# Later batches: probabilities, x and context split in SBUF and turned by DMA instead of on TensorE

## The chip, the core and the metric

The kernel runs on one core of a Trainium2 chip. The metric is the device time of one execution in microseconds (us), given as the median of several runs. Engine names are those of the profile: PE is TensorE (PEld its weight loads), DVE is VectorE, ACT is ScalarE, POOL is GpSimd, and SP is the queue that issues most DMAs.

## What is computed

A gated cross-attention block, then a mixture-of-experts block, over 64 batches of 128 rows with 256 columns:

```
x = x + tanh(g_xattn) * attention(layernorm(x), ctx, ctx)      # 16 heads of 16, rotary, softmax
x = x + tanh(g_ffn)   * ffn(layernorm(x), router, w1, w2, w3)
# attention: q, k, v = proj; w = softmax(q k^T * scale); out = (w v) Wo
# ffn: router -> softmax over the 512 rows of a group, per expert the 64 best rows
#      expert_out = (silu(rows @ w1) * (rows @ w2)) @ w3, weighted, added back to its rows
```

16 experts with a hidden size of 512; weights in float32. The kernel works with float16 pairs: each float32 operand is split in a high and a low half (HI, LO), and a product is three float16 matmuls (`three_pass`: HI.HI, HI.LO, LO.HI).

## The kernel before, in words

**Stages.** The first 16 batches run attention alone. From then on attention and experts are woven: the experts run in 128 units `u`, four steps `f` each, and every two units carry one batch of attention, `t = START + u // 2` with `START = 16`. So a batch has eight steps, `s = 4 * (u % 2) + f`, 0 to 7. In the first 16 units the expert weights are also loaded and split; later units reload the split halves from DRAM. After batch 63 the last 32 units run without attention.

**One step on PE** is written out by hand: `up_gate` (six matmuls with 512 columns), `up_value` (six), `down` of the unit before (twelve with 256 columns), `gather` for a later group (two), and between them the attention pieces of that step. The order of each engine is fixed in its own loop over `u` and `f`; nothing is reordered at run time. An instruction that waits holds everything behind it on its engine.

**Probabilities.** For each batch and each of four head groups `c`: `scores` (PE), `minima` (DVE), `exps` (ACT writes float32 `Pr` in SBUF), `turn_p` (PE transposes `Pr` against `ident`, four matmuls, into a PSUM bank), `p_high` (ACT casts that bank to `PT` HI), `p_low` (DVE subtracts: bank minus HI gives `PT` LO), `weigh_v` (PE, twelve small matmuls `V,PT`). After all four, `divide` and `att_out` (DVE) give `att`, `att_high` (ACT) and `att_low` (POOL) split it, and a DMA turns it (`turn_att`).

**x and context.** `norm_x` (ACT) writes `xn`; `turn_x` (PE) transposes `xn` and `c_in` against `ident`, four matmuls, `x_high` (ACT) and `x_low` (DVE) split them into `xT`. `project_qk` and `project_v` read `xT`; `bias_qk` (DVE) reads the bank of `project_qk`.

**One shared bank.** In the woven stage `turn_x`, the router's two matmuls (`route_1`, `route_2`), `project_qk`, `project_v` and `project_out` all write bank `M_ps`. `m_free(t, use)` lets each wait until the reader of the one before it in a fixed list (x, logits, o, qk, r2, r1, v, routing) is done. So `route_2` (step 4) waits for `bias_qk`, and `project_v` (step 6) waits for `route_act` (ACT, the pair `r_t`, `r_z`).

**Also on DVE**: `weighted` (`Y<-bank,slots`) frees the bank of `down`; `slots_of` reads `select`'s result from the same bank, `gate` and `gated` finish a step, and `picks` (`pick<-POS,iota`) makes the one-hot matrix that `gather` reads, one of four per unit at `f == 0`.

**On SP**, in order per batch: three weight reloads, `load_ctx`, `turn_h`, `load_res`, `store`, three reloads, `turn_att`, `load_x`, `turn_qk` (three turns by DMA).

Of the kernel before, what the change touches and what calls it, by code (L numbers as in the profile page):

```python
# [49 lines left out]
def flamingo_kernel(nc, io):  # L50
# [14 lines left out]
    with ctx:  # L65
# [103 lines left out]
        split = [nc.dram_tensor(f"w{i + 1}_split", [E, P, 2, D * F // P], F16).ap() for i in range(3)]  # L169
        pick = sb("pick", [P, 2, TILES, QE, 2, TOP], F16)  # L170
# [21 lines left out]
        def PT_bank(n, c):  # L192
            return banks[1] if n >= START or c % 2 == 0 or (n, c) == (START - 1, 3) else banks[5]

# [39 lines left out]
        s_xT_lo = sem("xT_lo")  # L234
        s_qk_ps = sem("qk_ps")
# [28 lines left out]
        s_p_lo = sem("p_lo")  # L264
        s_pv = sem("pv")
# [95 lines left out]
        def _(sp):  # L361
# [36 lines left out]
            def load_ctx(n):  # L398
                if has(n):
                    need(sp, s_xT_ps, n - 1)  # L400
                    need(sp, s_c_in_done, 16 * n)
                    sp.dma_start(c_in[:, n % 2, :], io["ctx"][n]).then_inc(s_c_in_done, 16)
# [48 lines left out]

            for t in range(FIRST, START):
# [12 lines left out]
                turn_h(t - 3)  # L465
                load_res(t - 1)
                store(t - 2)
                turn_att(t - 1)
                load_x(t + 6)
                turn_qk(t + 2)  # L470
                if t == 2:
                    for m in range(2):
                        keep_split(m, 0)
                        load(m, 1)

            for u in range(0, UNITS, 2):
# [17 lines left out]
                turn_att(t - 1)  # L494
# [3 lines left out]
                if u < E:  # L498
                    next_weights(1, u + 2)
                turn_qk(t + 2)  # L500
            sp.wait_ge(s_x1_out, 16 * NB)

        @block.gpsimd
        def _(pool):
# [155 lines left out]
            for u in range(UNITS):  # L660
                for f in range(FC):
# [19 lines left out]
                    if s == 5:  # L681
                        att_low(t - 1)
                    if s == 6:
                        rstd(t)
                    if s == 7:
# [9 lines left out]
        def _(pe):  # L695
# [13 lines left out]
            def m_free(t, use):  # L709
# [3 lines left out]
                while n >= START:  # L713
                    while at >= 0:
                        g, k = routed(n)
                        if order[at] == "x" and has(n + 3):
# [38 lines left out]
            def turn_p(n, c):  # L755
                if not has(n):
# [8 lines left out]
            def weigh_v(n, c):  # L765
# [6 lines left out]
                pe.wait_ge(s_p_lo, g + 1)  # L772
# [6 lines left out]
            def turn_x(n):  # L779
                if not has(n):  # L780
# [16 lines left out]
            def project_qk(n):  # L797
                if not has(n):
                    return
                pe.wait_ge(s_xT_lo, n + 1)  # L800
# [184 lines left out]
            for u in range(UNITS):  # L985
                q, i, t = u // QE, u % QE, START + u // 2
                for f in range(FC):
# [17 lines left out]
                    if s == 1 and k == 0:  # L1005
                        turn_logits(g, t)
                    if s == 2:
                        weigh_v(t - 1, 3)
                        project_out(t - 2)
                    if s == 3:  # L1010
                        project_qk(t + 3)
# [14 lines left out]
                    if s == 0:  # L1026
# [17 lines left out]
        def _(act):  # L1044
# [20 lines left out]
            def exps(n, c):  # L1065
                if has(n):
                    g = 4 * n + c
                    act.wait_ge(s_min_done, g + 1)
                    need(act, s_p_T, g - 1)
# [5 lines left out]
            def p_high(n, c):  # L1075
                if has(n):
# [5 lines left out]
            def x_high(n):  # L1082
                if has(n):
# [10 lines left out]
            def norm_x(n):  # L1094
                if has(n):
                    act.wait_ge(s_ln1_shift, n + 1)
                    act.wait_ge(s_x_in_done, 16 * (n + 1))
                    need(act, s_xT_ps, n)
# [105 lines left out]
            for u in range(UNITS):  # L1204
                q, i, t = u // QE, u % QE, START + u // 2
                for f in range(FC):
# [16 lines left out]
                    if s == 0:  # L1223
                        exps(t, 0)
                        x_high(t + 3)
                    if s == 1:
                        p_high(t - 1, 3)
# [4 lines left out]
                    if s == 3:  # L1232
                        p_high(t, 0)
                    if s == 4:
                        exps(t, 2)
                        att_high(t - 1)
                    if s == 5:
                        p_high(t, 1)
# [9 lines left out]
                    if s == 7:  # L1248
                        p_high(t, 2)
# [4 lines left out]
        def _(dve):  # L1254
# [17 lines left out]
            def p_low(n, c):  # L1272
                if has(n):
# [25 lines left out]
            def x_low(n):  # L1299
                if has(n):  # L1300
# [236 lines left out]
            for u in range(UNITS):  # L1537
                q, i, t = u // QE, u % QE, START + u // 2
                for f in range(FC):
# [4 lines left out]
                    if s == 0:  # L1544
                        p_low(t - 1, 2)
                    if s == 4:
                        p_low(t, 0)
                    if f == 0 and u:
                        slots_of(u - 1)
                    if s == 1:  # L1550
                        x_low(t + 3)
                        x_stats(t + 5)
                    if s == 2:
                        p_low(t - 1, 3)
# [10 lines left out]
                    if s == 6:  # L1565
                        p_low(t, 1)
# [4 lines left out]
                    if f == 0 and q + 1 < NQ:  # L1571
                        picks(q + 1, i)
# [18 lines left out]
                    gated(u, f)  # L1591
                    if f == 0 and u < E:
# [58 lines left out]
```

## Time and profile before

| | |
|---|---|
| median of 3 runs | 2747.76 us (2747.74 to 2750.92) |
| profiled execution, its own time | 2750.3 us |
| its span in the profile | 2748.5 us |
| PE busy | 2651.5 us, 96% |
| POOL busy | 2035.0 us, 74% |
| DVE busy | 1807.5 us, 66% |
| ACT busy | 1559.5 us, 57% |
| DMA queues: SP's, POOL's | 44.7%, 21.4% of 16 engines |

Busy shares are means over stages. The stage that the change touches (batches 24 to 63) lies at about 568 to 2198 us of the span; a batch takes 40.6 us there. Matmuls are pipelined: what one costs on PE is read from the start of its group to the start of the next, not from its duration.

### The profile page before, as it was taken

The page shows a single profiled execution, that of the slowest core. Times are in us where ns is not written, and L with a number is a line of the kernel's source. Part 1 is how long each engine was busy: PE and PEld are TensorE (multiplying, and loading weights), DVE is VectorE, ACT ScalarE, POOL GpSimd, SP SyncE. Part 2 cuts the span into 40 slices and gives each one's busy share as a digit, 9 for nine tenths or more (in the row PEclk, how much of TensorE's full clock was granted, in tenths as well). Part 3 has the DMA queues.
Part 4 walks back from the last instruction along what each step waited for, and adds up shares of the span by engine and source line. Part 5 has one row for each costly group of instructions (what it writes and reads, how often), then busy time and mean ns, then how long its engine had stood idle before and what let it go on. Part 6 is the DMA issues. An engine that isn't in the chain of part 4 may idle for free. (4 is left out here: it accounts for less than half of the span.)

```text
span 2748.5 us, 62403 instructions
## 1 busy us (share of the span) xinstructions
PE 2651.5 (96%) x21424; PEld 1794.3 (65%) x21424; DVE 1807.5 (66%) x3629; ACT 1559.5 (57%) x3610; POOL 2035.0 (74%) x1994
## 2 busy tenths in 40 slices
PE   6778999999999999999999999999999999999997
PEld 4665666666666666666666666666666666666664
DVE  5787889866676666766666666766667555544543
ACT  5787676665555565555555555555555544444442
POOL 5776887877777777777777777787777677676666
PEclk9999999999999999999999999999999999999999
DMA  5776897866666766766766766776666565555554
GB/s 134 165 138 154 206 226 201 208 147 140 149 144 132 158 143 125 160 141 129 154 141 128 154 143 133 152 142 136 148 136 140 125 132 132 131 133 125 124 125 89
DMA packets 458679, 400.32 MB, mean 146 GB/s; under 512 B 292480, under 2 KB 401024, under 8 KB 458368
## 3 DMA queue, kind: packets, MB, share of 16 engines
q1 hardware_dynamic: 384640, 329.18, 44.7%
q0 software_dynamic: 73728, 67.14, 21.4%
q8 instruction: 176, 2.88, 0.4%
q14 instruction: 135, 1.11, 0.1%
HBM read 228.43 MB, written 100.66 MB: 120 GB/s over the span
## 5 line engine op out<-in xcount | busy, mean ns | idle before, releaser
L45 PE MATMUL bank<-X,W 128*128 128x512 f16 x6144 | 1456.5, 379 | 3.1 <-DVE sg L1459 1.6
L633 POOL TENSOR_TENSOR U<-sg,U 128x512 f16<-128x512 f32 x512 | 615.1, 1201 | 440.6 <-ACT U L1046 440.0
L45 PEld LDWEIGHTS bank<-X,W 128*128 128x128 f16 x6144 | 582.8, 98 | 546.9 <-DVE sg L1459 4.3
L644 POOL DMA_INDIRECT out_dram<-Y,slot_row x512 | 805.2, 1573 | 170.7 <-issue 84.4
L45 PE MATMUL bank<-W,U 128*128 128x256 f16 x6144 | 754.2, 273 | 2.3 <-DVE Y L1437 1.7
L1452 DVE SCALAR_TENSOR_TENSOR sg<-sg,bank 128x512 f32<-128x512 f32 x512 | 351.4, 686 | 507.4 <-ACT sg L1160 506.9
L45 PEld LDWEIGHTS bank<-W,U 128*128 128x128 f16 x6144 | 594.5, 98 | 109.6 <-DVE Y L1437 2.6
L1046 ACT ACTIVATE U<-sg 128x512 f16<-128x512 f32 x512 | 323.1, 631 | 599.0 <-DVE sg L1459 598.6
L1160 ACT ACTIVATE sg<-bank 128x512 f32<-128x512 f32 x512 | 305.1, 596 | 285.5 <-PE bank L45 282.4
L1046 ACT ACTIVATE X<-bank 128x512 f16<-128x512 f32 (+1 forms) x513 | 301.2, 593 | 220.0 <-PE bank L889 215.7
L1437 DVE TENSOR_SCALAR Y<-bank,slots 128x256 f32<-128x256 f32 x512 | 246.0, 480 | 268.3 <-PE bank L45 267.3
L1459 DVE SCALAR_TENSOR_TENSOR sg<-bank,sg 128x512 f32<-128x512 f32 x512 | 350.0, 684 | 17.7 <-PE bank L45 0.2
L1071 ACT ACTIVATE Pr<-bank,mn 128x128 f32<-128x128 f32 x1024 | 290.9, 374 | 14.1 <-DVE mn L1269 13.7
L889 PE MATMUL bank<-pick,H 128*128 128x256 f16 x1024 | 195.1, 273 | 7.1 <-DVE pick L1426 5.6
L45 PE MATMUL bank<-WT,xT 128*128 128x256 f16 x1152 | 154.2, 282 | 26.2 <-DVE V L1256 15.4
L1269 DVE TENSOR_REDUCE mn<-bank 128x4 f32<-128x512 f32 x256 | 174.5, 682 | 5.6 <-PE bank L751 5.5
L1276 DVE TENSOR_TENSOR PT<-bank,PT 128x512 f16<-128x512 f32 x256 | 173.4, 677 | 3.5 <-ACT PT L1046 2.0
L762 PE MATMUL bank<-ident,Pr 128*128 128x128 f32 x1024 | 161.1, 281 | 0.8 <-ACT Pr L1071 0.8
L1046 ACT ACTIVATE PT<-bank 128x512 f16<-128x512 f32 x256 | 153.0, 597 | 2.9 <-PE bank L762 2.9
L45 PEld LDWEIGHTS bank<-V,PT 128*128 128x128 f16 x3072 | 111.6, 96 | 61.2 <-DVE PT L1276 26.1
L45 PEld LDWEIGHTS bank<-WT,xT 128*128 128x128 f16 x1152 | 110.0, 101 | 55.0 <-DVE V L1256 17.2
L1426 DVE TENSOR_TENSOR pick<-POS,iota 128x512 f16<-128x512 f16 x128 | 139.4, 1091 | 0.0
(123 smaller groups left out, 2653.0 us busy)
## 6 DMA issues: line engine op xcount, KB each, us to landing
W<-w_split SPq DMA_DIRECT2D x336, 512.0 KB, 5.6
w_raw<-in_w_dram SPq DMA_DIRECT2D x48, 512.0 KB, 5.6
w_split<-W SPq DMA_DIRECT2D x48, 512.0 KB, 3.5
x_in<-in_x_dram SPq DMA_DIRECT2D x64, 128.0 KB, 2.3
c_in<-in_ctx_dram SPq DMA_DIRECT2D x64, 128.0 KB
x_res<-in_x_dram SPq DMA_DIRECT2D x64, 128.0 KB
out_dram<-x SPq DMA_DIRECT2D x64, 128.0 KB, 1.9
out_dram<-Y,slot_row POOLq DMA_INDIRECT x512, 3.9
```

The costliest lines, as they stand in the source:

```text
L45: mm = eng.matmul(out, stationary(a, k), moving(b, k), start=(first and n == 0), stop=(last and n == len(todo) - 1), skip_group_check=True)
L633: pool.tensor_tensor(U[:, u % 2, LO, f, :], sg[:, f % 2, :], U[:, u % 2, HI, f, :], ALU.subtract).then_inc(s_u_lo, 1)
L644: pool.indirect_dma_start(out=out_rows, out_offset=bass.IndirectOffsetOnAxis(ap=slot_row[:, u % 2, t:t + 1], axis=0), in_=Y[:, t, :], in_o ...
L889: mm = pe.matmul(dst[:, 256 * k:256 * (k + 1)], H[:, n % RING, half, k * P:(k + 1) * P], pick[:, q % 2, b // 2, :, b % 2, :], start=True, ...
L1046: return act.activation(out, in_, ACT.Copy, scale=scale)
L1071: a = act.activation(Pr[:, c % 2, h, :], S_bank(n, c)[:, h * P:(h + 1) * P], ACT.Exp, bias=mn[:, c % 2, h:h + 1], scale=-1.0)
L1160: act.activation(sg[:, f % 2, :], G_ps[:, :], ACT.Tanh, scale=0.5 / W_UP).then_inc(s_th_done, 1)
L1269: dve.tensor_reduce(mn[:, c % 2, :], S_bank(n, c)[:, :].rearrange("p (h k) -> p h k", h=4), AX_X, ALU.min).then_inc(s_min_done, 1)
L1276: dve.tensor_tensor(PT[:, c % 2, LO, :, :], PT_bank(n, c)[:, :].rearrange("p (h q) -> p h q", h=4), PT[:, c % 2, HI, :, :], ALU.subtract). ...
L1437: dve.tensor_scalar(Y[:, t, :], Y_ps[:, 0:D], slots[:, u % 2, t, 0:1], None, ALU.mult).then_inc(s_y_sb, 1)
L1452: dve.scalar_tensor_tensor(out=sg[:, f % 2, :], in0=sg[:, f % 2, :], scalar=1.0, in1=G_ps[:, :], op0=ALU.add, op1=ALU.mult).then_inc(s_gat ...
L1459: dve.scalar_tensor_tensor(out=sg[:, f % 2, :], in0=V_ps[:, :], scalar=0.5 / (W_UP * W_UP), in1=sg[:, f % 2, :], op0=ALU.mult, op1=ALU.mul ...
```

## The change

From batch 24 on (`DMA_FROM`) the probabilities, and from batch 28 on (`X_FROM`) x and context, are no longer turned on PE. ACT and DVE split `Pr`, or `xn` and `c_in`, in SBUF into `PS` and `XS` (which reuse the buffers of the raw weights, free by then; the order prints them as `w_raw`), and a DMA on SP's queue turns both halves, 128 x 1024, into `PT` and `xT`. Everything around it is placed anew: `p_high` and `p_low` come one piece earlier, `weigh_v` one step later (two pieces behind `up_value` of another step), `divide` and `att_out` go from step 3 to step 4, `att_high` to step 5, `att_low` to step 6, x is split at steps 6 and 7 of the batch before. For all units, three of four `picks` are made after step 2 of the unit before their use. The diff's core:

```
+        DMA_FROM = START + E // 2
+        def by_dma(n):
+            return n >= DMA_FROM
+        X_FROM = START + E // 2 + 4
+        def x_by_dma(n):
+            return n >= X_FROM
...
+            def turn_probabilities(n, c):
+                if has(n) and by_dma(n):
+                    sp.wait_ge(s_ps_lo, turned(n, c) + 1)
+                    sp.wait_ge(s_pv, 4 * n + c - 1)
+                    need(sp, s_pT_in, 16 * turned(n, c))
+                    sp.dma_start_transpose(PT[:, c % 2, :, :, :].rearrange("p a h q -> p (a h) q"),
...
+            def turn_inputs(n):
+                if has(n) and x_by_dma(n):
+                    sp.wait_ge(s_xs_lo, n - X_FROM + 1)
...
@@ SP, per batch
+                turn_probabilities(t - 1, 3)
                 if u >= E:
                     for m in (2, 0, 1):
                         next_weights(m, u if m == 2 else u + 1)
...
+                turn_probabilities(t, 0)
                 store(t - 2)
+                turn_probabilities(t, 1)
                 next_weights(2, u + 1)
...
+                turn_probabilities(t, 2)
+                if by_dma(t - 1):
+                    turn_att(t - 1)
                 turn_qk(t + 2)
+                turn_inputs(t + 4)
@@ PE
             def turn_p(n, c):
-                if not has(n):
+                if not has(n) or by_dma(n):
                     return
...
             def turn_x(n):
-                if not has(n):
+                if not has(n) or x_by_dma(n):
                     return
...
+                    if s == 1 and by_dma(t - 1):
+                        weigh_v(t - 1, 2)
...
                     if s == 3:
+                        if by_dma(t - 1):
+                            weigh_v(t - 1, 3)
                         project_qk(t + 3)
                     if s == 4:
-                        weigh_v(t, 0)
+                        if not by_dma(t):
+                            weigh_v(t, 0)
                         route_2(t - 4)
                     if s == 5:
+                        if by_dma(t):
+                            weigh_v(t, 0)
                         route_1(t - 3)
                     if s == 6:
+                        if not by_dma(t):
+                            weigh_v(t, 1)
+                        project_v(t + 2)
+                    if s == 7 and by_dma(t):
                         weigh_v(t, 1)
-                        project_v(t + 2)
@@ ACT
+                if has(n) and by_dma(n):
+                    high(PS[:, c % 2, HI, :, :], Pr[:, c % 2, :, :]).then_inc(s_ps_hi, 1)
...
+                    high(XS[:, n % 2, HI, 0:K, :], xn[:, :])
+                    high(XS[:, n % 2, HI, K:2 * K, :], c_in[:, n % 2, :]).then_inc(s_xs_hi, 1)
...
                     if s == 6:
+                        if x_by_dma(t + 4):
+                            x_high(t + 4)
                         route_act(t - 3)
@@ DVE
+                    dve.tensor_tensor(PS[:, c % 2, LO, :, :], Pr[:, c % 2, :, :], PS[:, c % 2, HI, :, :],
+                                      ALU.subtract).then_inc(s_ps_lo, 1)
...
                     if s == 3:
                         add_att(t - 2)
+                    if s == (4 if by_dma(t - 1) else 3):
                         divide(t - 1)
                         att_out(t - 1)
                     if s == 4:
                         bias_qk(t + 3)
...
                     gated(u, f)
+                    if s == 7 and x_by_dma(t + 4):
+                        x_low(t + 4)
+                    if f == 2 and i + 1 < QE and q + 1 < NQ:
+                        picks(q + 1, i + 1)
```

Three places, all in batch 46. First PE at step 4, from `up_gate` (the first `X,W`) over `select` (`AUX,pick`), `up_value` and `route_2` (`rw,aT`) to `gather` (`pick,H`), before and then after:

```order
L45 MATMUL bank<-X,W 128x512 x6
L930 MATMUL bank<-AUX,pick 128x12 x4
L45 MATMUL bank<-X,W 128x512 x6
L45 MATMUL bank<-V,PT 128x17 x12
L45 MATMUL bank<-rw,aT 128x16 x3
L45 MATMUL bank<-W,U 128x256 x12
L762 MATMUL bank<-ident,Pr 128x128 x4
L889 MATMUL bank<-pick,H 128x256 x2
```

```order
L45 MATMUL bank<-X,W 128x512 x6
L993 MATMUL bank<-AUX,pick 128x12 x4
L45 MATMUL bank<-X,W 128x512 x6
L45 MATMUL bank<-rw,aT 128x16 x3
L45 MATMUL bank<-W,U 128x256 x12
L952 MATMUL bank<-pick,H 128x256 x2
```

`weigh_v` (`V,PT`) no longer stands between `up_value` and `route_2`, and `turn_p` is gone. DVE at the same place, steps 3 and 4, from `weighted` (`Y`) over `bias_qk` (`qk`) to `gate` (`sg<-sg,bank`), before and then after:

```order
L1437 TENSOR_SCALAR Y<-bank,slots 128x256
L1323 SCALAR_TENSOR_TENSOR x<-bank,x_scale,x_res 128x256
L1308 RECIPROCAL den<-bank 128x16
L1314 SCALAR_TENSOR_TENSOR att<-bank,den 128x256
L1452 SCALAR_TENSOR_TENSOR sg<-sg,bank 128x512
L1269 TENSOR_REDUCE mn<-bank 128x4
L1459 SCALAR_TENSOR_TENSOR sg<-bank,sg 128x512
L1437 TENSOR_SCALAR Y<-bank,slots 128x256
L1276 TENSOR_TENSOR PT<-bank,PT 128x512
L1445 TENSOR_REDUCE slots<-bank 64x8 x2
L1352 SCALAR_TENSOR_TENSOR qk<-bank,bqk 128x512
L1452 SCALAR_TENSOR_TENSOR sg<-sg,bank 128x512
```

```order
L1551 TENSOR_SCALAR Y<-bank,slots 128x256
L1437 SCALAR_TENSOR_TENSOR x<-bank,x_scale,x_res 128x256
L1566 SCALAR_TENSOR_TENSOR sg<-sg,bank 128x512
L1372 TENSOR_REDUCE mn<-bank 128x4
L1573 SCALAR_TENSOR_TENSOR sg<-bank,sg 128x512
L1551 TENSOR_SCALAR Y<-bank,slots 128x256
L1378 TENSOR_TENSOR w_raw<-Pr,w_raw 128x512
L1559 TENSOR_REDUCE slots<-bank 64x8 x2
L1422 RECIPROCAL den<-bank 128x16
L1428 SCALAR_TENSOR_TENSOR att<-bank,den 128x256
L1466 SCALAR_TENSOR_TENSOR qk<-bank,bqk 128x512
L1566 SCALAR_TENSOR_TENSOR sg<-sg,bank 128x512
```

`divide` and `att_out` (`den`, `att`) moved from before step 3's `gate` to just ahead of `bias_qk`. Second place: ACT at step 6, from `gate_tanh` (`sg<-bank`) to `exps` (`Pr`), before and then after:

```order
L1160 ACTIVATE sg<-bank 128x512
L1062 ACTIVATE r_t<-bank 128x128
L1063 ACTIVATE r_z<-bank 128x128
L1071 ACTIVATE Pr<-bank,mn 128x128 x4
L1046 ACTIVATE U<-sg 128x512
```

```order
L1254 ACTIVATE sg<-bank 128x512
L1120 ACTIVATE w_raw<-xn 128x256
L1120 ACTIVATE w_raw<-c_in 128x256
L1136 ACTIVATE r_t<-bank 128x128
L1137 ACTIVATE r_z<-bank 128x128
L1148 ACTIVATE Pr<-bank,mn 128x128 x4
```

The two passes of `x_high` now stand between `gate_tanh` and `route_act`. Third place: SP's queue from `turn_qk` on, over the first three reloads (`W<-w_split`), to the second three, before and then after:

```order
L447 DMA_TRANSPOSE QT<-QS 128x8x128
L450 DMA_TRANSPOSE KT<-KS 128x8x128 x2
L386 DMA W<-w_split 128x2048 x3
L402 DMA c_in<-in_ctx_dram 128x256
L409 DMA_TRANSPOSE hT<-H 128x4x128
L417 DMA x_res<-in_x_dram 128x256
L423 DMA out_dram<-x 128x256
L386 DMA W<-w_split 128x2048 x3
```

```order
L476 DMA_TRANSPOSE QT<-QS 128x8x128
L479 DMA_TRANSPOSE KT<-KS 128x8x128 x2
L495 DMA_TRANSPOSE xT<-w_raw 128x8x128
L486 DMA_TRANSPOSE PT<-w_raw 128x8x128
L412 DMA W<-w_split 128x2048 x3
L431 DMA c_in<-in_ctx_dram 128x256
L438 DMA_TRANSPOSE hT<-H 128x4x128
L446 DMA x_res<-in_x_dram 128x256
L486 DMA_TRANSPOSE PT<-w_raw 128x8x128
L452 DMA out_dram<-x 128x256
L486 DMA_TRANSPOSE PT<-w_raw 128x8x128
L412 DMA W<-w_split 128x2048 x3
```

Two more turns stand ahead of the first three reloads, and two more (with their waits) between those and the second three.

## Rows read from the trace of the kernel before

**Rows 1.** Windows, us: busy of PE, PEld, DVE, ACT, POOL; PEclk, DMA, GB/s
```profile
30.00:37.00 7.00, 3.77 (x28) 2.86 (x26) 2.59 (x5) 2.53 (x6) 4.97 (x8) 1.00 0.73 150
300.00:420.00 120.00, 117.89 (x953) 79.77 (x952) 104.52 (x167) 82.39 (x176) 98.24 (x88) 1.00 0.91 219
568.00:2198.00 1630.00, 1624.71 (x13323) 1104.72 (x13321) 1076.85 (x2215) 934.90 (x2208) 1245.31 (x1215) 1.00 0.67 142
```

**Rows 2.** Waits of PE in 568 to 2198: us in total, times, longest
```profile
PE bank L889 <- DVE pick L1426: 2.5, 3, 1.1
PE bank L45 <- ACT r_z L1063: 1.0, 5, 0.2
```

**Rows 3.** Timeline of PE in batch 46: start, duration, line, tiles, count
```profile
1483.13 0.60 PE L762 MATMUL bank<-ident,Pr 128*128 128x128 f32 x4
1483.57 0.38 PE L889 MATMUL bank<-pick,H 128*128 128x256 f16 x2
...
1492.13 0.45 PE L45 MATMUL bank<-V,PT 128*128 128x17 f16 x12
1492.43 0.22 PE L45 MATMUL bank<-rw,aT 128*128 128x16 f16 x3
...
1501.77 0.45 PE L45 MATMUL bank<-V,PT 128*128 128x17 f16 x12
1502.08 0.81 PE L45 MATMUL bank<-WT,xT 128*128 128x256 f16 x6
...
1510.33 0.25 PE L930 MATMUL bank<-AUX,pick 128*128 128x12 bf16 x4
```

**Rows 4.** Timeline of DVE in batch 46, and the start of 47
```profile
1484.13 0.25 DVE L1308 RECIPROCAL den<-bank 128x16 f32<-128x16 f32 x1
1484.41 0.42 DVE L1314 SCALAR_TENSOR_TENSOR att<-bank,den 128x256 f32<-128x256 f32 x1
...
1489.82 0.68 DVE L1276 TENSOR_TENSOR PT<-bank,PT 128x512 f16<-128x512 f32 x1
1491.02 0.38 DVE L1445 TENSOR_REDUCE slots<-bank 64x8 f32<-64x24 f32 x2 [0.52 <-PE bank L930]
1491.42 0.69 DVE L1352 SCALAR_TENSOR_TENSOR qk<-bank,bqk 128x512 f32<-128x512 f32 x1
1492.03 0.68 DVE L1452 SCALAR_TENSOR_TENSOR sg<-sg,bank 128x512 f32<-128x512 f32 x1
...
1509.28 0.47 DVE L1437 TENSOR_SCALAR Y<-bank,slots 128x256 f32<-128x256 f32 x1
```

**Rows 5.** Timeline of ACT in batch 46, steps 5 and 6
```profile
1498.16 0.72 ACT L1046 ACTIVATE KS<-rot_a 128x256 f16<-128x256 f32 x2
...
1500.68 0.60 ACT L1160 ACTIVATE sg<-bank 128x512 f32<-128x512 f32 x1 [0.70 <-PE bank L45]
1501.17 0.27 ACT L1062 ACTIVATE r_t<-bank 128x128 f32<-128x128 f32 x1
1501.33 0.28 ACT L1063 ACTIVATE r_z<-bank 128x128 f32<-128x128 f32 x1
```

**Rows 6.** Timeline of all engines at step 6 of batch 17
```profile
306.72 1.07 ACT L1046 ACTIVATE W<-w_raw 128x1024 f16<-128x1024 f32 x1
...
307.82 0.30 ACT L1063 ACTIVATE r_z<-bank 128x128 f32<-128x128 f32 x1
...
308.18 0.83 PE L45 MATMUL bank<-WT,xT 128*128 128x256 f16 x6 [0.43 <-ACT r_z L1063]
```

**Rows 7.** By tile, `att` and `pick`: duration in ns, min/median/max
```profile
L598 POOL TENSOR_TENSOR att<-att x64: 665/1238/2260, 55.0 to 2222.8; 128x256 f16<-128x256 f32 x64
...
L1426 DVE TENSOR_TENSOR pick<-POS,iota x128: 679/924/3016, 226.3 to 2651.4; 128x512 f16<-128x512 f16 x128
```

**Rows 8.** Timeline of all engines: a reload's issue, and the `up_gate` that needs it
```profile
1512.58 1.54 SPq L386 DMA_DIRECT2D W<-w_split  x3
...
1530.09 1.46 PE L45 MATMUL bank<-X,W 128*128 128x512 f16 x6
```

More of the change, by code:

```diff
@@ L399, in load_ctx @@
                 if has(n):
-                    need(sp, s_xT_ps, n - 1)
+                    if x_by_dma(n - 2):
+                        sp.wait_ge(s_xs_lo, n - 1 - X_FROM)
+                    else:
+                        need(sp, s_xT_ps, n - 1)
                     need(sp, s_c_in_done, 16 * n)
@@ L493, in _ @@
                     next_weights(1, u + 2)
-                turn_att(t - 1)
+                if not by_dma(t - 1):
+                    turn_att(t - 1)
                 if u < E:
@@ L680, in _ @@
                         rotate_sum(t + 2)
-                    if s == 5:
+                    if s == 5 and not by_dma(t - 1):
                         att_low(t - 1)
@@ L715, in m_free @@
                         g, k = routed(n)
-                        if order[at] == "x" and has(n + 3):
+                        if order[at] == "x" and has(n + 3) and not x_by_dma(n + 3):
                             pe.wait_ge(s_xT_lo, n + 4)
@@ L771, in weigh_v @@
                     need(pe, s_att_sb, n)
-                pe.wait_ge(s_p_lo, g + 1)
+                if by_dma(n):
+                    pe.wait_ge(s_pT_in, 16 * (turned(n, c) + 1))
+                else:
+                    pe.wait_ge(s_p_lo, g + 1)
                 for hh in range(4):
@@ L1025, in _ @@
                         down(u - 1, f)
-                    if s == 0:
+                    if s == 0 and not by_dma(t - 1):
                         weigh_v(t - 1, 2)
@@ L1068, in exps @@
                     act.wait_ge(s_min_done, g + 1)
-                    need(act, s_p_T, g - 1)
+                    if by_dma(n) and turned(n, c) > 1:
+                        act.wait_ge(s_ps_lo, turned(n, c) - 1)
+                    else:
+                        need(act, s_p_T, g - 1)
                     for h in range(4):
@@ L1075, in p_high @@
             def p_high(n, c):
-                if has(n):
+                if has(n) and by_dma(n):
+                    if turned(n, c) == 0:
+                        act.wait_ge(w_lo[0], E)
+                    need(act, s_pT_in, 16 * (turned(n, c) - 1))
+                    act.wait_ge(s_exp_done, 4 * n + c + 1)
+                    high(PS[:, c % 2, HI, :, :], Pr[:, c % 2, :, :]).then_inc(s_ps_hi, 1)
+                elif has(n):
                     g = 4 * n + c
@@ L1082, in x_high @@
             def x_high(n):
-                if has(n):
+                if has(n) and x_by_dma(n):
+                    if n == X_FROM:
+                        act.wait_ge(w_lo[1], E)
+                    need(act, s_xT_in, 16 * (n - 1 - X_FROM))
+                    act.wait_ge(s_xn_ready, n + 1)
+                    act.wait_ge(s_c_in_done, 16 * (n + 1))
+                    high(XS[:, n % 2, HI, 0:K, :], xn[:, :])
+                    high(XS[:, n % 2, HI, K:2 * K, :], c_in[:, n % 2, :]).then_inc(s_xs_hi, 1)
+                elif has(n):
                     act.wait_ge(s_xT_ps, n + 1)
@@ L1272, in p_low @@
             def p_low(n, c):
-                if has(n):
+                if has(n) and by_dma(n):
+                    dve.wait_ge(s_ps_hi, turned(n, c) + 1)
+                    dve.tensor_tensor(PS[:, c % 2, LO, :, :], Pr[:, c % 2, :, :], PS[:, c % 2, HI, :, :],
+                                      ALU.subtract).then_inc(s_ps_lo, 1)
+                elif has(n):
                     g = 4 * n + c
@@ L1550, in _ @@
                     if s == 1:
-                        x_low(t + 3)
+                        if not x_by_dma(t + 3):
+                            x_low(t + 3)
                         x_stats(t + 5)
                     if s == 2:
-                        p_low(t - 1, 3)
+                        if not by_dma(t - 1):
+                            p_low(t - 1, 3)
+                        if by_dma(t):
+                            p_low(t, 0)
                         x_moments(t + 5)
@@ L1565, in _ @@
                     if s == 6:
-                        p_low(t, 1)
+                        p_low(t, 2 if by_dma(t) else 1)
                     if s == 2 and g is not None and k == 0:
@@ L1570, in _ @@
                     gate(u, f)
-                    if f == 0 and q + 1 < NQ:
-                        picks(q + 1, i)
+                    if f == 0 and i == 0 and q + 1 < NQ:
+                        picks(q + 1, 0)
                     if s == 0:
```

67 lines of the change are left out of this document (55 added, 12 removed).

## Prediction

> **What bounds the kernel now.** I read the windows first. In 568 to 2198 us, where batches 24 to 63 run, PE is busy for 1624.71 of 1630 us at a granted clock of 1.00; DVE has 66%, ACT 57%, POOL 76% and the DMA engines 67% [rows 1]. Then the waits of PE there: nothing but single us in total, 2.5 on `pick` and 1.0 on `r_z` [rows 2]. So PE issues matmuls without a gap: a batch takes 1630 / 40 = 40.75 us because its matmuls take that long. Whatever leaves PE is gained in full, and whatever makes PE wait is lost in full. Third, the timeline of one batch on all engines, for two things: what a group costs PE (start to the start of the next), and how close behind PE the engines run that it waits for. The margins are thin: `route_2` starts at 1492.43, and the DVE pass that it needs ended at 1491.42 + 0.69 = 1492.11 [rows 3, 4]; `project_v` starts at 1502.08, and its `r_z` ended at 1501.61 [rows 3, 5]. The reader should see that in both places it is `weigh_v` that fills the time until the other engine is ready.
>
> **What is removed.** `turn_p` holds PE from 1483.13 to 1483.57, 0.44 us [rows 3]. Four per batch, 40 batches: 40 x 4 x 0.44 = 70.4 us. `turn_x` is four matmuls of the same form, taken at the same 0.44, for batches 28 to 63: 36 x 0.44 = 15.8 us. Together 86.2 us. `weigh_v` is moved, not removed, and costs the same 0.31 wherever it stands.
>
> **New wait at step 4.** `route_2` writes the shared bank and so waits for `bias_qk`. DVE's order there is `slots_of`, then now `divide` and `att_out`, then `bias_qk`. `slots_of` can't start earlier, since it waits for `select` on PE (0.52 idle ahead of it at 1491.02). From 1491.42 on: `divide` holds DVE 0.28 (1484.13 to 1484.41), `att_out` lasts 0.42 of which about 0.08 overlap the next pass (`bias_qk` lasts 0.69, and the next one starts 0.61 later), so 0.34; `bias_qk` then starts at 1492.04 and ends at 1492.73 [rows 4]. From the end of a pass to PE's start it is 0.06: 307.82 + 0.30 = 308.12 to 308.18 [rows 6]. So `route_2` could start at 1492.79. PE is ready for it at 1492.13, where `weigh_v` started, because that has gone to step 5 [rows 3]. A stall of 0.66 us, and behind it in PE's queue stands `down`, so nothing fills it. From batch 25 to 63 that is 39 x 0.66 = 25.7 us. Bounds: 0.04 if `divide` were somehow hidden (1492.11 + 0.06 against 1492.13), 0.96 if `p_low` is late by 0.8, more than its cover of 0.5.
>
> **New wait at step 6.** `project_v` waits for `route_act`, and two `x_high` passes are now ahead of that on ACT. Two Copy passes of 128x256 lasted 0.72 together at 1498.16; with the overlap that `gate_tanh` shows (lasts 0.60, next start 0.49 later) they hold ACT for 0.61. `r_z` then ends at 1501.61 + 0.61 = 1502.22, PE starts at 1502.28 and is ready at 1501.77, `weigh_v` having gone to step 7 [rows 3, 5, 6]. A stall of 0.51 us, 36 times (steps that split x of batches 28 to 63): 18.4 us. The trace has this stall already: in batch 17 one cast of weights, 1.07 us, stands in the same place on ACT, and PE idled 0.43 us for `r_z` although `weigh_v` was still ahead [rows 6].
>
> **Edits with cover.** `x_low` adds two DVE passes ahead of `weighted` at step 0, on whose end `select` waits. The nearest row is `att_out`, 0.42 for 128x256, so 0.7 to 0.84. The cover: `weighted` ended at 1509.75 and `select` started at 1510.33, 0.58, and `weigh_v` at step 7 moves PE back by 0.31: 0.89 [rows 3, 4]. It just fits; I take 0.1 us a batch, 36 x 0.1 = 3.6, and 0 to 0.5 as its bounds. `p_low` at step 4 had 0.5 us of idle time behind it, and takes the 0.68 of the row from PSUM, or as much as 1.2 [rows 4]. The earlier picks take away at most the 2.5 us of [rows 2]; I count these. `att_low` moves from step 5 to 6 on POOL: POOL is idle for a quarter of the stage, and who needs it is `turn_att`, whose result is used one batch later.
>
> **The DMAs.** Each turn of 128x1024 goes into SP's queue. In 30 to 37 us there are three such turns and two small loads, and the DMA engines are busy for 0.73 x 7 = 5.1 us [rows 1]: at most 1.70 us a turn. A batch now has 0.67 x 40.75 = 27.3 us of DMA; five turns more give 35.8 of about 39.7 us, or 0.90. That is no more than 300 to 420 us show, 0.91, where PE was still busy for 117.89 of 120 us [rows 1]. Their latency is covered by steps: pieces are split at steps 2, 4, 6 and 0 and used at 5, 7, 1 and 3, three steps or some 15 us later, x at step 7 for step 3. On SP two turns with their waits now stand ahead of each set of reloads. A reload's issue ended at 1514.12 and its first user started at 1530.09 [rows 8], 16 us, against at most 2 x 1.70 us of transfers and as much issue time. I count nothing, and at most a few us.
>
> **Sum.** 86.2 - 25.7 - 18.4 - 3.6 + 2.5 = 41.0 us less. The profiled execution took 2750.3 us, so 2709.3; the median of the runs lies 2.5 below it, so 2706.8, said as 2707. A batch would take 40.75 - 1.0 = 39.7 us.
>
> **A rule against it.** The POOL pass `att` lasts 0.665 us at least, 1.24 in the median and 2.26 at most, for one shape; DVE's `pick` 0.68, 0.92 and 3.02 [rows 7]: passes on these two engines stretch, and both read two tensors in SBUF. `p_low` and `x_low` become such passes, which from PSUM they were not. The Trainium skill (SBUF — State Buffer, Who interferes with whom) says that a DVE instruction with two SBUF inputs contends with a GpSimd instruction that reads SBUF; by that rule the stretch above is the shared interface, and the trace agrees in the spread of [rows 7].
>
> The Trainium skill (VectorE: DVE Perf Modes, The three transpose paths) gives 1309 ns for a 128x128 block turned by DMA against 390 ns on TensorE. If the eight blocks of a turn added up, an estimate of 10.5 us a turn, the DMA alone would need some 80 us a batch; the trace disagrees, as three turns fit in the seven us of [rows 1].
>
> **Rivals.** (1) *Contention*: the two `x_low` passes at step 7 and `p_low` at step 0 and 4 stretch as `pick` does, by 0.24 in the median to 0.5. At step 0, two `x_low` passes outgrow the cover: 2 x 0.24 gives some 0.4 us more a batch, 2 x 0.5 gives 0.9; 36 x 0.4 = 14 and 36 x 0.9 = 32, so 2721 to 2739. For it: POOL is busy 76% of the time. Against it: at 1509 to 1510 POOL waits for ACT in this batch. Chance 0.20. (2) *No new waits*: the two stalls don't come, since the engines have slack that I don't see: 86.2 + 2.5 = 88.7 less, 2659. Against it stand the orders of both engines and [rows 6]. Chance 0.10. (3) *Slower*: DMA becomes the bound. It decides where a turn costs more than (40.75 - 27.3) / 5 = 2.7 us; at 3.0 us the batch takes 27.3 + 15.0 = 42.3 us, 1.55 more, x 40 = 62, so 2810. Against it: 1.70 at most in [rows 1], though there hardly anything else was moving. Chance 0.06. (4) *Nothing*: PE is not the bound, the transposes were free: 2748. Against it, 1624.71 of 1630 busy and no waits [rows 1, 2]. Chance 0.03. My forecast has the rest, 0.61.
>
> **How the numbers follow.** 2707 is the likeliest; by itself it covers about 2693 to 2719, the two stalls a quarter smaller or larger. The range is 2672 to 2738: below, one stall missing (2681 or 2688) and part of rival 2; above, all but the last of rival 1. Left out: most of rival 2, rivals 3 and 4, a little of rival 1, some 0.2. A change within 0.2%, about what a measurement can tell from none, is 2742 to 2753. Faster: the forecast, rival 2 and most of rival 1, 0.61 + 0.10 + 0.17 = 0.88. Same: rival 4 and the end of rival 1, 0.05. Slower: rival 3 and a stall that I have not seen, 0.07.
>
> **What would show it.** In the changed kernel's waits, PE should wait for `qk` (DVE) some 39 times, 26 us in total, and for `r_z` (ACT) 36 times, 18 us, each time of one size; almost never for `pick`, and never for the DMA into `PT` or `xT`. The window 568 on should show a DMA share of 0.80 to 0.90 and a clock of 1.00. Waits of `select` for `Y`, or `p_low` above 0.9 us, would speak for rival 1; PE waiting for a DMA or for the reloaded `W` for rival 3; a batch of 38.5 us for rival 2. I am wrong if PE's waits lie at another step than 4 and 6, or if PE is no longer the engine that sets the pace.

## The result, and the profile after

The changed kernel takes 2728.69 us in the median (2727.03 to 2729.86), the kernel before 2747.94 beside it: a ratio of 0.9927, with a 95% interval of 0.9915 to 0.9939. It is 19.3 us faster, where 41 were forecast: the right direction and inside the range, at less than half the size. The profiled execution took 2727.03 us, its span is 2725.2.

The window of the changed stage, with the columns of [rows 1], then PE's waits there (us in total, times, longest), beside [rows 2]:

```profile
568.00:2180.00 1612.00, 1563.82 (x12520) 1007.38 (x12518) 1202.26 (x2248) 945.50 (x2239) 1295.65 (x1214) 1.00 0.85 175
```

```profile
PE bank L45 <- DVE qk L1466: 27.5, 36, 1.1
PE bank L45 <- ACT r_z L1137: 12.2, 36, 0.3
PE bank L993 <- DVE Y L1551: 1.8, 5, 0.6
```

The clock is 1.00 as before, the DMA share 0.85 and no wait names `PT`, `xT` or `W`: the DMAs do what was hoped. PE, idle for 5 of 1630 us before, now idles for 48 of 1612. The two waits of the forecast are there, 36 times each. (The forecast had 39 for `qk`; but `bias_qk` works for the batch three ahead, so the last three batches have none.) But a wait in this list begins where the last matmul's modelled end lies, some 0.16 us after PE could start the next group, so the list shows less than what is lost. The lost time I read from start to start instead. Here is PE in batch 42, at steps 0, 4 and 6 (start, duration, line, tiles, count, idle before it):

```profile
1292.57 1.46 PE L45 MATMUL bank<-X,W 128*128 128x512 f16 x6
1294.07 0.26 PE L993 MATMUL bank<-AUX,pick 128*128 128x12 bf16 x4
1294.18 1.46 PE L45 MATMUL bank<-X,W 128*128 128x512 f16 x6
1295.79 1.47 PE L45 MATMUL bank<-W,U 128*128 128x256 f16 x12 [0.15 <-issue]
...
1314.39 1.45 PE L45 MATMUL bank<-X,W 128*128 128x512 f16 x6
1316.76 0.22 PE L45 MATMUL bank<-rw,aT 128*128 128x16 f16 x3 [0.92 <-DVE qk L1466]
1317.00 1.47 PE L45 MATMUL bank<-W,U 128*128 128x256 f16 x12
...
1324.80 1.46 PE L45 MATMUL bank<-X,W 128*128 128x512 f16 x6
1326.60 0.83 PE L45 MATMUL bank<-WT,xT 128*128 128x256 f16 x6 [0.34 <-ACT r_z L1137]
```

A group of six with 512 columns costs 1.29 to 1.30 when nothing is in the way. At step 0 `select` starts 0.20 late (1.50 after the group) and `down` 0.32 late (1.61); at step 4 `route_2` starts 1.08 late (2.37), and `down` 0.24 after it; at step 6 `project_v` is 0.50 late (1.80). In the kernel before `down` started 0.08 after `route_2`, in batch 46:

```profile
1492.43 0.22 PE L45 MATMUL bank<-rw,aT 128*128 128x16 f16 x3
1492.51 1.47 PE L45 MATMUL bank<-W,U 128*128 128x256 f16 x12
```

The same for 36 batches between 650 and 2090 us, in us lost per batch. Worked out from the timelines: the time from the first `up_gate` matmul of a step to that of the next, mean over the batches, less the median of the same step in `e6_all` below, where PE hardly waits. The last column is the sum over all eight steps; steps not shown lose less than 0.08 each. Other choices of the 36 batches move single entries by up to 0.07 and the sums by up to 0.13. For `e7_no_x` the 0.44 of `turn_x` at step 0 are taken off.

| kernel | step 0 | step 4 | step 6 | all |
|---|---|---|---|---|
| forecast for the changed kernel | 0.10 | 0.66 | 0.51 | 1.27 |
| changed kernel | 0.56 | 1.07 | 0.50 | 2.08 |
| e1_plow_psum | 0.20 | 0.91 | 0.49 | 1.61 |
| e2_bias_first | 0.57 | 0.53 | 0.49 | 1.59 |
| e3_xhigh_later | 0.59 | 1.06 | 0.00 | 1.65 |
| e5_plow_late | 0.21 | 0.90 | 0.49 | 1.71 |
| e7_no_x | 0.00 | 0.93 | 0.01 | 0.94 |
| e9_rest | 0.67 | 0.53 | 0.01 | 1.15 |
| e11_xlow_front | 0.00 | 0.97 | 0.49 | 1.49 |
| e12_all_but_plow | 0.02 | 0.24 | 0.00 | 0.31 |

What the engines do that PE waits for, DVE first (batch 42 again, before steps 0 and 4), then ACT before step 6:

```profile
1291.59 0.77 DVE L1457 TENSOR_SCALAR h<-x,ln_mv,ln_rs 128x256 f32<-128x256 f32 x1
1292.27 0.68 DVE L1573 SCALAR_TENSOR_TENSOR sg<-bank,sg 128x512 f32<-128x512 f32 x1
1292.88 0.41 DVE L1409 TENSOR_TENSOR w_raw<-xn,w_raw 128x256 f16<-128x256 f32 x1
1293.21 0.41 DVE L1411 TENSOR_TENSOR w_raw<-c_in,w_raw 128x256 f16<-128x256 f32 x1
1293.54 0.47 DVE L1551 TENSOR_SCALAR Y<-bank,slots 128x256 f32<-128x256 f32 x1
1293.94 1.46 DVE L1378 TENSOR_TENSOR w_raw<-Pr,w_raw 128x512 f16<-128x512 f32 x1
1295.32 0.37 DVE L1559 TENSOR_REDUCE slots<-bank 64x8 f32<-64x24 f32 x2
...
1313.37 1.61 DVE L1378 TENSOR_TENSOR w_raw<-Pr,w_raw 128x512 f16<-128x512 f32 x1
1314.90 0.37 DVE L1559 TENSOR_REDUCE slots<-bank 64x8 f32<-64x24 f32 x2
1315.30 0.26 DVE L1422 RECIPROCAL den<-bank 128x16 f32<-128x16 f32 x1
1315.59 0.42 DVE L1428 SCALAR_TENSOR_TENSOR att<-bank,den 128x256 f32<-128x256 f32 x1
1315.93 0.68 DVE L1466 SCALAR_TENSOR_TENSOR qk<-bank,bqk 128x512 f32<-128x512 f32 x1
```

```profile
1325.49 0.41 ACT L1120 ACTIVATE w_raw<-xn 128x256 f16<-128x256 f32 x1
1325.80 0.41 ACT L1120 ACTIVATE w_raw<-c_in 128x256 f16<-128x256 f32 x1
1326.11 0.27 ACT L1136 ACTIVATE r_t<-bank 128x128 f32<-128x128 f32 x1
1326.26 0.28 ACT L1137 ACTIVATE r_z<-bank 128x128 f32<-128x128 f32 x1
```

The four chains end at PE's late starts: `Y` at 1294.01 (`select` 1294.07), `slots_of` at 1295.69 (`down` 1295.79), `bias_qk` at 1316.61 (`route_2` 1316.76), `r_z` at 1326.54 (`project_v` 1326.60). In the second and the third stand passes of `p_low` of 1.46 and 1.61 us where [rows 4] had 0.68. The groups on the profile's page say the same of all of them (us busy, mean ns; before, `p_low` took 0.68 [rows 4] and `pick` 1.09 in the mean); behind them `norm_h` from 568 to 2120 us, after and before:

```profile
L1378 DVE TENSOR_TENSOR w_raw<-Pr,w_raw 128x512 f16<-128x512 f32 x160 | 197.1, 1232 | 0.0
...
L1540 DVE TENSOR_TENSOR pick<-POS,iota 128x512 f16<-128x512 f16 x128 | 186.2, 1457 | 0.0
```

```profile
L1457 DVE TENSOR_SCALAR h<-x,ln_mv,ln_rs 128x256 f32<-128x256 f32 x38 | 25.3, 666 | 0.0
L1343 DVE TENSOR_SCALAR h<-x,ln_mv,ln_rs 128x256 f32<-128x256 f32 x39 | 17.4, 446 | 0.0
```

### The profile page after: what moved, and what is told of

The parts are those of the page before. It is cut to its first block and busy times, and to the rows that moved or that the text cites. A ratio compares the mean times of both kernels' runs of the same rounds, so it can differ in the third digit from the quotient of the medians.

```text
span 2725.2 us, 61102 instructions
## 1 busy us (share of the span) xinstructions
PE 2586.1 (95%) x20640; PEld 1693.2 (62%) x20640; DVE 1925.3 (71%) x3665; ACT 1574.7 (58%) x3646; POOL 2089.7 (77%) x1994
## 5 line engine op out<-in xcount | busy, mean ns | idle before, releaser
L699 POOL DMA_INDIRECT out_dram<-Y,slot_row x512 | 831.7, 1624 | 173.9 <-issue 85.7
L688 POOL TENSOR_TENSOR U<-sg,U 128x512 f16<-128x512 f32 x512 | 653.5, 1276 | 366.4 <-ACT U L1120 363.5
L45 PEld LDWEIGHTS bank<-W,U 128*128 128x128 f16 x6144 | 587.0, 98 | 120.5 <-issue 22.6
L1378 DVE TENSOR_TENSOR w_raw<-Pr,w_raw 128x512 f16<-128x512 f32 x160 | 197.1, 1232 | 0.0
L1540 DVE TENSOR_TENSOR pick<-POS,iota 128x512 f16<-128x512 f16 x128 | 186.2, 1457 | 0.0
L45 PE MATMUL bank<-V,PT 128*128 128x17 f16 x3072 | 115.9, 171 | 16.0 <-DVE PT L1383 14.9
L626 POOL TENSOR_TENSOR rot_b<-qk,rope 128x256 f32<-128x256 f32 x128 | 117.8, 1156 | 0.0
```

What stands on the lines that cost most here:

```text
L45: mm = eng.matmul(out, stationary(a, k), moving(b, k), start=(first and n == 0), stop=(last and n == len(todo) - 1), skip_group_check=True)
L688: pool.tensor_tensor(U[:, u % 2, LO, f, :], sg[:, f % 2, :], U[:, u % 2, HI, f, :], ALU.subtract).then_inc(s_u_lo, 1)
L699: pool.indirect_dma_start(out=out_rows, out_offset=bass.IndirectOffsetOnAxis(ap=slot_row[:, u % 2, t:t + 1], axis=0), in_=Y[:, t, :], in_o ...
L1378: dve.tensor_tensor(PS[:, c % 2, LO, :, :], Pr[:, c % 2, :, :], PS[:, c % 2, HI, :, :], ALU.subtract).then_inc(s_ps_lo, 1)
L1540: dve.tensor_tensor(pick[:, q % 2, b2, :, :, :], pos.rearrange("p b i -> p i b").unsqueeze(3).broadcast_to([P, QE, 2, TOP]), iota[:, :].un ...
```

## The experiments

My theory after the result: the removed transposes are gained in full, and what is lost is what stands ahead, on DVE and ACT, of the three passes that PE waits for. Rivals: the DMA traffic (0.67 to 0.85) slows everything; `p_low` beside POOL is the whole loss; or the transposes were worth less than 86 us.

**Is it the stretched p_low?** `e1_plow_psum` lets its first input come from an idle PSUM bank (so what it subtracts from is not `Pr`), `e5_plow_late` leaves it in SBUF and moves it at steps 0 and 4 behind `gated`:

```
-  dve.tensor_tensor(PS[:, c % 2, LO, :, :], Pr[:, c % 2, :, :], PS[:, c % 2, HI, :, :], ...
+  dve.tensor_tensor(PS[:, c % 2, LO, :, :], banks[1][:, :].rearrange(...), PS[:, c % 2, HI, :, :], ...
```

```
-                    if s == 0:
-                        p_low(t - 1, 3 if by_dma(t - 1) else 2)
-                    if s == 4:
-                        p_low(t, 1 if by_dma(t) else 0)
...
                     gated(u, f)
+                    if s == 0 and by_dma(t - 1):
+                        p_low(t - 1, 3)
+                    if s == 4 and by_dma(t):
+                        p_low(t, 1)
```

> The changed kernel, with p_low reading its first input from PSUM bank 1, which lies idle in this stage, instead of from Pr in SBUF. The low halves are therefore not those of the probabilities; all instructions, waits and turns stay. Theory C (contention: p_low became 1.23 us in the mean because both of its inputs lie in SBUF, and POOL reads SBUF at the same time): p_low falls back to about 0.68 us, the waits of PE at step 0 (down, for slots_of behind p_low) and the surplus at step 4 go, some 0.7 us a batch in 37 batches, 26 us: about 2702 us. Theory D (DMA traffic, whose share rose from 0.67 to 0.85, stretches the pass): p_low stays near 1.2 us, since it still reads and writes SBUF beside the same transfers, and the time stays at 2729 us. Theory G (the transposes were worth less than counted): also 2729 us.

> The changed kernel, with p_low at steps 0 and 4 moved behind gated, so that it no longer stands ahead of slots_of; both inputs still in SBUF. Theory C with the place as the cause (a stretched pass costs only where select, slots_of and down wait behind it): p_low stays at 1.0 to 1.4 us, but some 0.7 us a batch comes back: about 2702 us. If POOL's reads are what is slowed and that sets the pace, or DVE is short of time altogether: 2725 us or more, with waits of PE for sg or U instead.

`e1_plow_psum` took 2710.22 us (ratio 0.9857, 0.984 to 0.9873), `e5_plow_late` 2715.19 (0.9876, 0.986 to 0.9893). The group of `p_low` in `e1_plow_psum` from 568 to 2120 us, then its window:

```profile
L1378 DVE TENSOR_TENSOR w_raw<-bank,w_raw 128x512 f16<-128x512 f32 x155 | 105.2, 679 | 0.0
```

```profile
568.00:2120.00 1552.00, 1514.89 (x12205) 985.92 (x12204) 1040.55 (x2198) 925.55 (x2188) 1230.15 (x1189) 1.00 0.85 178
```

The pass is back at 0.68 with the same DMA share, so the stretch is not the traffic's. Its price is 13 to 18 us, less than the 26 that I expected: in the table `e1_plow_psum` takes 0.36 from step 0 and 0.16 from step 4. At step 4 0.90 stay even with no `p_low` ahead of `slots_of`; the rows of that place in `e5_plow_late`, DVE and then PE:

```profile
1311.36 0.68 DVE L1466 SCALAR_TENSOR_TENSOR qk<-bank,bqk 128x512 f32<-128x512 f32 x1
```

```profile
1312.18 0.22 PE L45 MATMUL bank<-rw,aT 128*128 128x16 f16 x3 [0.59 <-DVE qk L1466]
1312.42 1.47 PE L45 MATMUL bank<-W,U 128*128 128x256 f16 x12
```

From the end of `bias_qk` to PE's start it is 0.14 here, not the 0.06 that I took from [rows 6], and the group that starts after the wait then lasts 0.24 to the next start instead of 0.08. So 0.66 + 0.08 + 0.16 = 0.90. Why a short group costs more after a wait no run here shows.

**Is it what stands ahead?** `e2_bias_first` puts `bias_qk` ahead of `divide` and `att_out` at step 4; `e3_xhigh_later` puts the two `x_high` passes behind `route_act` at step 6; `e9_rest` does both:

```
+                    if s == 4:
+                        bias_qk(t + 3)
                     if s == (4 if by_dma(t - 1) else 3):
                         divide(t - 1)
                         att_out(t - 1)
-                    if s == 4:
-                        bias_qk(t + 3)
```

```
+                        route_act(t - 3)
                         if x_by_dma(t + 4):
                             x_high(t + 4)
-                        route_act(t - 3)
```

> The changed kernel, with bias_qk ahead of divide and att_out on DVE at step 4; nothing else moved. If route_2 waits for bias_qk because divide and att_out hold DVE for 0.62 us ahead of it, this gives 39 x 0.62 = 24 us back: about 2705 us, and PE's wait for qk falls from 27.5 us to under 8. If what route_2 waits for is mainly the stretched p_low ahead of slots_of, less than 10 us: above 2719. If the wait only moves on to weigh_v at step 5 (att_sb): 2729 us with a new wait of PE for att.

> The changed kernel, with the two x_high passes behind route_act on ACT at step 6. If they are what project_v waits for, PE's wait for r_z goes, 36 x 0.50 = 18 us: about 2711 us. If ACT is simply late there (then exps and the next step's tanh are late instead): 2725 to 2729 us.

> Two of the four moves together: bias_qk ahead of divide, x_high behind route_act; p_low and x_low stay where the new kernel has them. Step by step, the new kernel loses 0.56 us a batch at step 0, 1.07 at step 4, 0.50 at step 6; the first move alone left 0.53 at step 4, the second alone left none at step 6. If losses at different steps add, 2728.7 - 36 x (0.54 + 0.50) = 2691, with step 0 at 0.56 still. If they don't (PE that runs ahead meets the next late pass), more than 2700.

They took 2710.74 us (ratio 0.9867, 0.985 to 0.9883), 2714.64 (0.9875, 0.9858 to 0.9891) and 2694.58 (0.9803, 0.9786 to 0.9819). PE's waits in `e9_rest`, 568 to 2120 us:

```profile
PE bank L993 <- DVE Y L1551: 8.9, 21, 1.1
PE bank L45 <- DVE qk L1466: 7.9, 22, 0.8
```

Both orders cost what the table says: 0.54 at step 4 and 0.50 at step 6 go when the order is changed; 0.53 stay at step 4, where `p_low` still stands ahead of `slots_of`. The losses at the two steps add (2728.7 - 18.0 - 14.1 = 2696.6). Up to a tenth of a us more is lost at step 0 (the waits for `Y`): with `x_high` later, the first of the two `x_low` passes lasts 0.65 us in the mean, not 0.42, in `e3_xhigh_later` and `e9_rest`.

**What is lost at step 0?** `e7_no_x` keeps x and context on PE (`X_FROM = 1000`); `e11_xlow_front` only puts `x_low` at step 7 ahead of `gate`:

```
+                    if s == 7 and x_by_dma(t + 4):
+                        x_low(t + 4)
                     gate(u, f)
...
                     gated(u, f)
-                    if s == 7 and x_by_dma(t + 4):
-                        x_low(t + 4)
```

> x and context stay on PE for all batches, so only the probabilities are turned by DMA. By the terms of the prediction the two edits on x nearly cancel: 15.8 us of turn_x come back, the wait for r_z at step 6 goes (18.4), and x_low at step 7 no longer delays select: 2728.7 + 15.8 - 18.4 - 3.6 gives 2722, PE's wait for r_z under 2 us. If the step 0 loss is due to x_low rather than to p_low, up to 14 us better: 2712. If DMA traffic set the pace (one turn of five fewer), better as well, but with the waits for qk shrinking too; if they stay at 27 us, traffic is not what they come from.

> The new kernel with one edit: the two x_low passes at step 7 go ahead of gate instead of behind gated. It asks what the 0.56 us at step 0 are. If the two x_low passes cause all of it (they make Y late, and push p_low, slots_of and with them down into POOL's passes), it goes to zero as in the kernel without x: 2728.7 - 20 = 2709. If p_low ahead of slots_of loses there by itself, 0.36 us stay and only the 0.2 for Y go: 2721. If x_low ahead of gate makes U late instead, 2730 or more.

`e7_no_x` took 2702.59 us (ratio 0.9831, 0.9815 to 0.9847): with 15.8 us of transposes more on PE it is 26 us *faster* than the changed kernel. `e11_xlow_front` took 2706.67 (0.9844, 0.9827 to 0.986). In both, step 0 loses nothing. PE's waits of `e7_no_x`, 568 to 2120 us, in full:

```profile
PE bank L45 <- DVE qk L1466: 22.3, 36, 1.1
```

So the two `x_low` passes behind `gated` are what starts the whole loss at step 0. Themselves they are not stretched (0.41 each in the rows above). They push `Y` past `select`, and `p_low` with `slots_of` behind it past `down`. With `p_low` short or elsewhere (`e1_plow_psum`, `e5_plow_late`) 0.20 for `Y` stay. And they are why `p_low` is long at this step. Here are `p_low` at step 0 and POOL's pass on `U` in batch 42 of the changed kernel, then the same two in `e11_xlow_front`:

```profile
1293.94 1.46 DVE L1378 TENSOR_TENSOR w_raw<-Pr,w_raw 128x512 f16<-128x512 f32 x1
1293.69 1.16 POOL L688 TENSOR_TENSOR U<-sg,U 128x512 f16<-128x512 f32 x1 [1.50 <-ACT U L1120]
```

```profile
1285.37 0.68 DVE L1378 TENSOR_TENSOR w_raw<-Pr,w_raw 128x512 f16<-128x512 f32 x1
1285.80 1.27 POOL L688 TENSOR_TENSOR U<-sg,U 128x512 f16<-128x512 f32 x1 [1.50 <-ACT U L1120]
```

In the changed kernel `p_low` starts 0.24 us behind the start of that pass (mean of batches 28 to 61) and lasts 1.43; with `x_low` elsewhere it starts 0.41 to 0.42 ahead of it and lasts 0.68 (`e11_xlow_front`) and 0.73 (`e7_no_x`). No run has a stretched `p_low` at step 0 without `x_low` ahead of it.

**The picks.** `e4_picks_only` is the kernel before with only the move of the picks; `e10_picks_back` is the changed kernel without it (its edit is shown):

```
                     gate(u, f)
-                    if f == 0 and i == 0 and q + 1 < NQ:
-                        picks(q + 1, 0)
+                    if f == 0 and q + 1 < NQ:
+                        picks(q + 1, i)
...
-                    if f == 2 and i + 1 < QE and q + 1 < NQ:
-                        picks(q + 1, i + 1)
```

> The kernel before with only the move of the picks. The prediction counted at most 2.5 us (PE's waits for pick in the trace): 2745 to 2747.5, picks longer than 1236 ns in the mean if the new place meets more of POOL's passes. Slower than 2750 would say that the move of the picks is itself one of the losses.

> The new kernel with all four picks back at f == 0, as before. Theory (order): pick then stands at step 4 behind the late bias_qk and gate, two steps ahead of its gather only; the gather waits, 0.2 to 0.5 us each batch: 2735 to 2748; batches then all of one length, since every batch has two picks, not three and one in turn. Rival (contention): the moved picks last 1719 ns in the mean and those at f == 0 1236, so the move itself costs DVE about 1 us a batch; back at their place p_low is later by nothing, and the time falls to 2715 to 2725. By the prediction: 2.5 us slower, 2731.

2739.83 us (ratio 0.9964, 0.995 to 0.9978) and 2736.83 (0.9955, 0.9938 to 0.9972): by the medians the move gains 9.2 us in the kernel before and 8.1 in the changed one, although it makes a pick longer. I had counted 2.5, from [rows 2]. The traces bear that out in the first of the two alone. No edit changes an instruction that runs ahead of the first woven batch, and yet that batch starts anywhere from 229.1 to 236.3 us in the thirteen traces (the mean granted clock from 30 to 75 us differs: 1.00 in the changed kernel's trace, 0.82 in that of `e10_picks_back`). Counted from its start, the move gains 7.9 us in the kernel before and 3.5 in the changed one. Nor does the gather wait as I expected of `e10_picks_back`: PE waits for `pick` four times there, 3.1 us in all. By the timelines, batches 29, 37, 45 and 53 of the kernel before took 41.8 to 42.5 us, not 40.6, and in `e4_picks_only` 41.0 to 41.4. In batch 29 the time is lost at step 6, where `up_value` and `project_v` start 0.47 and 0.36 late, for `gated` and `r_z`, since the pick at step 4 took 1.54 and made DVE late, and ACT behind it. [rows 2] leave out the waits for `gated` (`sg`, 1.6 us in five), and the list understates them all.

**All together.** `e6_all` moves `bias_qk` ahead of `slots_of`, `p_low` at steps 0 and 4 behind `gated`, `x_high` behind `route_act` and `x_low` ahead of `gate`; `e12_all_but_plow` does the same without moving `p_low`:

```
+                    if s == 4:
+                        bias_qk(t + 3)
                     if f == 0 and u:
                         slots_of(u - 1)
```

> Four places at once: bias_qk ahead of slots_of at step 4, p_low at steps 0 and 4 behind gated, x_high behind route_act, x_low at step 7 ahead of gate. If the loss is only a matter of what stands ahead of whom, nearly the gross gain should appear: 2747.5 - 86.2 gives 2661, and with 0.1 to 0.4 us a batch left at other places 2665 to 2677; PE waits for neither qk nor r_z. If the three parts simply add (17.9 + 14.0 + 13.5 below 2728.7, as measured one by one), 2683. If the stretch of passes beside POOL moves with the passes, so that gate or gated stands late instead, no better than the best single one, 2705 to 2712.

> The kernel with all moves (2655.5) less one: p_low at steps 0 and 4 back ahead of slots_of. It asks whether a stretched p_low costs anything once x_low and bias_qk stand elsewhere. If it is p_low's stretch that costs, 0.36 us at step 0 and 0.16 to 0.5 at step 4 come back, 36 x 0.5 to 0.9: 2674 to 2687. If it costs only on top of the others, 2656 to 2662.

`e6_all` took 2655.49 us (2654.65 to 2656.8), a ratio of 0.9662 (0.9646 to 0.9678): the best of all, 94 us faster than the kernel before and 73 faster than the changed one. `e12_all_but_plow` took 2662.95 (0.9683, 0.9667 to 0.9699). The window of `e6_all`, PE's largest waits there, and its DVE passes (568 to 2120 us: us busy, mean ns):

```profile
568.00:2090.00 1522.00, 1518.88 (x12394) 1005.71 (x12393) 1184.65 (x2230) 931.71 (x2217) 1280.80 (x1202) 1.00 0.91 183
```

```profile
PE bank L45 <- DVE qk L1466: 1.3, 4, 0.3
PE bank L45 <- DVE L L1474: 0.8, 1, 0.8
```

```profile
L1378 DVE TENSOR_TENSOR w_raw<-Pr,w_raw 128x512 f16<-128x512 f32 x160 | 160.6, 1004 | 0.0
...
L1540 DVE TENSOR_TENSOR pick<-POS,iota 128x512 f16<-128x512 f16 x81 | 137.1, 1693 | 0.0
L1411 DVE TENSOR_TENSOR w_raw<-c_in,w_raw 128x256 f16<-128x256 f32 x36 | 37.9, 1054 | 0.0
```

PE is busy for all but 3 of 1522 us, with the DMA engines at 0.91, and a batch takes 38.39 us where it took 40.61 in the kernel before: 2.22 less, five times 0.44. This refutes the DMA traffic as a cause, and the doubt about the transposes. And the DVE passes are still stretched; one half of `x_low`, now beside POOL's passes, lasts 1.05 in the mean instead of 0.41. The stretch costs only where a pass that PE waits for stands right behind it: `p_low` at its old place costs 7.5 us, not the 18 that I expected at the least. Most of that lies at step 4, where it lasts 1.22 in the mean; at step 0 it starts ahead of POOL's pass again, lasts 0.74 and costs next to nothing.

## Why the prediction was half right

**What bounds, and the gross gain: right.** 86.2 us were forecast for the transposes; `e6_all` gains 94, of which 8 to 9 are the picks' as measured in the kernel before.

**Step 6: right.** 0.51 forecast, 0.50 measured, and it goes with the order of ACT.

**Step 4: right place, size too small.** 0.66 forecast, 1.07 measured. The chain `slots_of`, `divide`, `att_out`, `bias_qk` is as said. To it come 0.08 more from DVE's end to PE's start, 0.16 for a short group that starts after a wait, and 0.16 because `p_low` lasts 1.27 in the mean there (1.61 in the row) and makes `slots_of` late. The bounds, 0.04 to 0.96, did not hold it: I had named "as much as 1.2" for `p_low` and no restart.

**Step 0: the step that failed.** "It just fits; I take 0.1" for `x_low`, by a cover of 0.89. Measured 0.56, above its bounds of 0 to 0.5. The two `x_low` passes hold DVE for 0.66, as said; two other things were left out. The chain ahead of `Y` holds `norm_h`, 0.77 in the rows above; it reads SBUF, and its mean rose from 446 to 666 ns. With it the cover is gone: 0.23 left by my count, less 0.37, less 0.06 to PE's start, is the 0.20 by which `select` is late. (In most batches of that trace `select` follows it: 0.21 late where `norm_h` takes 0.77, 0.09 where it takes 0.65, on time in batch 32, where it takes 0.48. No run took the stretch from `norm_h` alone, and why it is longer than before stays open.) The larger part, 0.32, is `p_low`. It stands between `Y` and `slots_of` at step 0 too, on which `down` waits, and I costed it at step 4 alone; `x_low` pushes it behind the start of POOL's pass, where it lasts 1.43. By the prediction's own sign it was wrong here: PE waits at a step other than 4 and 6.

**The picks: mis-sized the other way**, 2.5 against 3.5 to 9.2; in the kernel before, 7.9 by the traces.

**The sum** then reads 86.2 + 7.9 - 36 x (0.56 + 1.07 + 0.50) = 17.4 us, against 16.8 in the two traces from the first woven batch on and 19.3 by the medians. Against the forecast of 41.0: 16.6 more lost at step 0, 12.8 more at step 4, 0.4 less at step 6, 5.4 more gained by the picks.

**The rivals.** Contention, 2721 to 2739, holds the measured time, and its sign, `p_low` above 0.9 us, is there. But that it holds it is partly luck: it named `x_low` and `p_low` and took its price from `x_low` alone, which did not stretch; `p_low` and `norm_h` did. Taking the stretch from `p_low` gives back 18 of the 22 us that were missing, and moving `x_low` alone gives back 22, since `p_low` is then short at step 0 without being touched: stretch and order make one loss together, and either edit takes most of it away. No new waits (2659) is what a better order reaches. DMA as the bound: the share of 0.85 lies in the forecast's 0.80 to 0.90, and PE never waited on a turn.

## What to carry to other kernels

When an engine without gaps is relieved, the time that it used to spend there was also the cover of its neighbours: list every pass between two passes that it waits for, at every step where the change puts something in, with its longest duration in the trace and not its shortest. Put a moved pass where nothing that the bottleneck waits for stands close behind it; here four such moves turned a gain of 19 us into one of 94. A pass made late can also become long, if it then falls behind the start of another engine's pass; look at both timelines. Read lost time from start to start, since the list of waits leaves out what lies under modelled ends.

## What of the hardware was not expected

A DVE subtraction of 128x512 with both inputs in SBUF took 0.67 to 0.68 us in all 49 cases of `e5_plow_late` in which no arithmetic pass of POOL ran beside it, and 1.21 in the mean in the 111 in which one did (from the overlap of the two timelines). With one input in PSUM it took 0.67 to 0.68 in 157 cases of the kernel before, 124 of them beside such a pass. Which pass starts first matters: in the changed kernel `p_low` took 0.67 to 0.70 in the 15 cases in which it started ahead of the POOL pass beside it, and 1.29 in the mean of the 144 in which that was already running. `pick` reached 3.6. The Trainium skill (SBUF — State Buffer, Who interferes with whom) says that a DVE instruction with two SBUF inputs contends with a GpSimd instruction that reads SBUF; these rows agree, and add the price, about 0.5 us on 0.68. The same section lists `tensor_scalar`, of which `norm_h` is one, among the operations that can contend in some modes. It took 0.40 to 0.41 in the ten cases without a pass beside it (568 to 2168 us of the kernel before, the changed one and `e6_all`); with one beside it, it took 0.67 in the mean of the changed kernel's 38 cases, but 0.45 in the 33 of the kernel before. Which mode it ran in no run here shows.
